# Expert gates as three bf16 parts on 96 rows, spread by one bf16 product each, in the last experts' stage

### Which function is being tuned?

```python
# x: (224 tokens of this core, 128), E = 8 experts, 256 hidden
xn = layernorm(layernorm(x)) * gamma + beta
p = clip(softmax(clip(xn @ router_w.T)), 1e-8, 1)
gate = p where p is one of the two largest of its token, else 0     # (tokens, 8)
for e in range(8):
    xe = gate[:, e] * xn
    g, u = split(xe @ gate_up_w[e].T)
    y += (silu(g) * u) @ down_w[e].T
x = x + y
```

### What was edited?

The gates are split into three bf16 parts on VectorE (copy, rest, copy, rest), at columns 0, 32 and 64 of a tile of 96 columns that GpSimd has zeroed. TensorE turns this tile by a bf16 product with a bf16 identity into 96 rows, which ScalarE copies as bf16. The selector has 96 rows, with ones in three of them for each expert, so that one bf16 product adds the three parts. GpSimd makes it with three selections of 32 rows where it was one of 8 rows. Two more filler products stand ahead of the turn.

```diff
-        gate_t = r.sb("gate_t", [E, NTOK])
-        pick = r.sb("pick", [E, E, 128])
+        gate_t = r.sb("gate_t", [96, NTOK], BF16)
+        pick = r.sb("pick", [96, E, 128], BF16)
+        parts, rest = r.sb("parts", [TT, NT, 96], BF16), r.sb("rest", [TT, NT, E])
+        turner = r.sb("turner", [TT, TT], BF16)
...
+                pool.wait_ge(router.ordered, 2)
+                nc.gpsimd.memset(parts[:, :, :], 0.0).then_inc(zeroed, 1)
+                nc.gpsimd.tensor_copy(turner[:, :], ident[0:TT, 0:TT]).then_inc(zeroed, 1)
                 nc.gpsimd.memset(pick[:, :, :], 1.0).then_inc(picked, 1)
-                pool.wait_ge(picked, 1)
-                nc.gpsimd.affine_select(out=pick[:, :, :], in_=pick[:, :, :], compare_op=ALU.is_equal, fill=0.0,
-                                        base=0, pattern=[[-1, E], [0, 128]], channel_multiplier=1)\
-                    .then_inc(picked, 1)
+
+                for k in range(3):
+                    pool.wait_ge(picked, k + 1)
+                    rows = pick[32 * k:32 * k + 32, :, :]
+                    nc.gpsimd.affine_select(out=rows, in_=rows, compare_op=ALU.is_equal, fill=0.0,
+                                            base=0, pattern=[[-1, E], [0, 128]], channel_multiplier=1)\
+                        .then_inc(picked, 1)
...
-                norm.keep_clock(y_ps, 17)
-                router.turn(pe, ident, turned_ps)
+                norm.keep_clock(y_ps, 19)
+                pe.wait_ge(zeroed, 2)
+                pe.wait_ge(split, 4)
+                for t in range(NT):
+                    mm = nc.tensor.matmul(turned_ps[0:96, TT * t:TT * t + TT], parts[:, t, :], turner[:, :],
+                                          start=True, stop=True)
+                mm.then_inc(turned, 1)
...
-                act.wait_ge(router.turned, 1)
-                nc.scalar.activation(gate_t[:, :], turned_ps[0:E, 0:NTOK], ACT.Copy).then_inc(gates_copied, 1)
+                act.wait_ge(turned, 1)
+                nc.scalar.activation(gate_t[:, :], turned_ps[0:96, 0:NTOK], ACT.Copy).then_inc(gates_copied, 1)
...
                 router.vector(dve, logit_ps)
+                dve.wait_ge(router.gates, 1)
+                dve.wait_ge(zeroed, 1)
+                p = router.p
+                nc.vector.tensor_copy(parts[:, :, 0:E], p[:, :, :]).then_inc(split, 1)
+                dve.wait_ge(split, 1)
+                nc.vector.tensor_tensor(rest[:, :, :], p[:, :, :], parts[:, :, 0:E], ALU.subtract).then_inc(split, 1)
+                dve.wait_ge(split, 2)
+                nc.vector.tensor_copy(parts[:, :, 32:32 + E], rest[:, :, :]).then_inc(split, 1)
+                dve.wait_ge(split, 3)
+                nc.vector.tensor_tensor(parts[:, :, 64:64 + E], rest[:, :, :], parts[:, :, 32:32 + E], ALU.subtract)\
+                    .then_inc(split, 1)
```

More of the change, by code:

```diff
@@ L395, in silu_experts @@
         mean_ps, var_ps, logit_ps, turned_ps = g_ps[0], g_ps[1], u_ps[0], u_ps[1]
-        (picked, gates_copied, normed, gate_ready, xe_ready, g_ready, u_ready, silu_done, h_ready, h_used, added) = (
-            r.sem(s) for s in ("picked", "gates_copied", "normed", "gate_ready", "xe_ready", "g_ready", "u_ready",
+        (picked, zeroed, split, turned, gates_copied, normed, gate_ready, xe_ready, g_ready, u_ready, silu_done, h_ready, h_used, added) = (
+            r.sem(s) for s in ("picked", "zeroed", "split", "parts_turned", "gates_copied", "normed", "gate_ready", "xe_ready", "g_ready", "u_ready",
                                "silu_done", "h_ready", "h_used", "added"))
@@ L453, in down @@
                             .then_inc(h_used, 1)
-                pe.wait_ge(picked, 2)
+                pe.wait_ge(picked, 4)
                 pe.wait_ge(gates_copied, 1)
```

### What did one profiled run look like?

One profiled execution on the slowest core, in us unless ns is written; L12 is line 12 of the kernel. 1 busy time (PEld: TensorE's weight loads), 2 busy tenths in 40 slices (PEclk: granted clock), 3 DMA queues, 4 the chain that ended last, 5 costly groups with the idle time before them and its releaser, 6 DMA issues. The chain is left out here.

```text
span 491.2 us, 9132 instructions; the slowest of 8 cores (487.0 to 491.2 us)
## 1 busy us (share of the span) xinstructions
PE 450.1 (92%) x3106; PEld 303.8 (62%) x3106; DVE 327.0 (67%) x748; ACT 244.6 (50%) x478; POOL 153.7 (31%) x277
## 2 busy tenths in 40 slices
PE   9699977999999969987578999999999999997996
PEld 8366664899999869976455544443434343335885
DVE  5678927999899527725589677777778787303432
ACT  4799830444433526625491354566556445562221
POOL 1074500877777331312086441111111111111000
PEclk9989999999999998989779999999999999998899
DMA  7850012333000039543500505003610410000800
GB/s 134 289 152 4 0 45 72 113 114 108 28 1 1 1 59 294 110 113 80 118 17 1 118 11 118 2 2 65 147 34 1 104 25 3 1 1 10 249 1 9
DMA packets 21240, 33.86 MB, mean 69 GB/s; under 512 B 5417, under 2 KB 13150, under 8 KB 21194
## 3 DMA queue, kind: packets, MB, share of 16 engines
q1 hardware_dynamic: 20794, 32.44, 25.4%
q0 software_dynamic: 400, 0.84, 0.8%
HBM read 20.50 MB, written 0.11 MB: 42 GB/s over the span
## 5 line engine op out<-in xcount | busy, mean ns | idle before, releaser
L1977 ACT ACTIVATE cross_p<-cross_s_ps 125x896 f32<-125x896 f32 x96 | 88.1, 917 | 87.6 <-PE cross_s_ps L1896 87.6
L2031 DVE TENSOR_TENSOR cross_top<-cross_a_ps,cross_top 125x448 f32<-125x448 f32 x158 | 91.1, 618 | 31.4 <-PE cross_a_ps L1852 30.9
L1509 POOL TENSOR_TENSOR cross_ring<-cross_ring,cross_shift 125x224 f32<-125x224 f32 x87 | 63.8, 768 | 29.2 <-ACT cross_shift L1483 18.5
L1999 POOL COPY cross_v<-all_v 125x64 f32<-125x64 f32 x96 | 22.7, 237 | 140.2 <-PE cross_o_ps L1915 140.2
L1451 PE MATMUL cross_o_ps<-cross_ctx_n,cross_ring 125*112 125x129 f32 x384 | 57.1, 276 | 0.7 <-ACT cross_ring L1494 0.7
L1915 PE MATMUL cross_o_ps<-cross_p,cross_v 125*20 125x224 f32 x768 | 55.2, 360 | 0.7 <-ACT cross_p L1977 0.7
L1451 PEld LDWEIGHTS cross_o_ps<-cross_ctx_n,cross_ring 125*112 125x112 f32 x384 | 52.2, 176 | 3.7 <-ACT cross_ring L1494 1.4
L1896 PE MATMUL cross_s_ps<-cross_s_x,all_k_both 128*128 128x448 bf16 x192 | 53.0, 358 | 0.0
L1416 PE MATMUL cross_s_ps<-cross_q,context_ctx_t 128*125 128x224 f32 x192 | 51.5, 358 | 1.5 <-PEq L31 1.5
L1896 PE MATMUL cross_s_ps<-cross_s_y,keys_k_y 128*128 128x448 bf16 x192 | 52.0, 352 | 0.0
L1852 PE MATMUL cross_a_ps<-cross_s_y,keys_k_y 128*128 128x448 bf16 x174 | 48.4, 355 | 2.3 <-DVE cross_s_y L2014 1.9
(11 more groups left out here) (346 smaller groups left out, 764.9 us busy)
## 6 DMA issues: line engine op xcount, KB each, us to landing
experts_w<-in_L_ffn_W SPq DMA_DIRECT2D x8, 512.0 KB, 9.3
cross_ctx_n<-in_ctx_n SPq DMA_DIRECT2D x4, 750.0 KB
all_k_both<-keys_k_hi SPq DMA_DIRECT2D x32, 93.8 KB
all_k_both<-keys_k_mid SPq DMA_DIRECT2D x32, 93.8 KB
cross_mask<-in_mask SPq DMA_DIRECT2D x4, 656.2 KB
keys_k_y<-all_hidden SPq DMA_DIRECT2D x4, 656.2 KB
context_ctx_t<-in_ctx_t SPq DMA_DIRECT2D x3, 750.0 KB, 10.0
experts_gu<-in_L_ffn_gate_up_w SPq DMA_DIRECT2D x4, 512.0 KB
```

The lines of the kernel that those rows point to most:

```text
L1509: nc.gpsimd.tensor_tensor(ring[:, m % RING, :], ring[:, m % RING, :], shift[m // KT % 2][:, :], ALU.add).then_inc(shifted_p, 1)
L1977: nc.scalar.activation(p[m % NP][:, :, :], s_ps[0:KP, GU * (m % 2):GU * (m % 2) + GU, 0:GQ], ACT.Exp)\
L1999: nc.gpsimd.tensor_copy(v_1[:, m % NV, :, 0:DH], keys.v[:, n // 2, t, first:first + HU * DH] .rearrange("p (h c) -> p h c", h=HU)).then_in ...
L2031: nc.vector.tensor_tensor(top[n % 2][:, k, :], bank, top[n % 2][:, k, :], ALU.max)\
```

### How fast was the old version?

| | before |
|---|---|
| median of 3 runs | 496.53 us (496.47 to 496.83) |
| profiled execution, its own time | 492.9 us |
| span of its slowest core (core 0) | 491.2 us |
| spans of the 8 cores | 487.0 to 491.2 us |
| granted TensorE clock, mean of core 0 | 0.969 |
| busy over the span | PE 92%, DVE 67%, ACT 50%, POOL 31% |
| last block, first product to last operation | 451.3 to 487.4 us |

### What was predicted before the run?

From the first expert to the last, TensorE was taken to bound the kernel. Six spreads save 4.0 us, less 0.6 us lost ahead of the experts: 496.5 - 3.4 = 493.1 us, range 492.3 to 494.2 us.

### Faster or slower?

The edit saved 0.87% of the run time.

The changed kernel took 491.94 us (median of 9 runs, 490.13 to 493.83) against 496.53 us before. The ratio is 0.9913, with a 95% interval of 0.989 to 0.9935: 4.3 us faster, 3.2 to 5.5 us by the interval.

A forecast was written before the change was run, and what follows sets the result against it.

The forecast's parts named there:

- main term: Stretch of the experts: six spreads costing 0.76 us each would cost 0.095 us, saving 4.0 us.
- The twin: First block: bf16 product, 96-row selector, 228 columns, between fp32 products; 0.095 us each, no gap behind, taken as new cost.
- VectorE and ScalarE keep up: Experts: both should keep up with shorter spreads, since the chain is on TensorE where no spread stands too.
- The step that failed: Ahead of the experts: GpSimd's three selections end well before 462 and meet VectorE only where fillers cover it.
- net loss of 0.6 us: Ahead of the experts: turn ends some 0.9 us later, first spread gives back about 0.3 us.
- forecast of 3.4 us: Whole kernel: 4.0 us saved by six spreads less 0.6 us lost ahead of the experts, giving 493.1 us.
- The other side: Experts' first eight microseconds or so: longer TensorE idle lowers the clock, some 4 us more, 497.6 us; chance of slower 0.03.

The follow-up runs named there:

- second profile: Profile of the changed kernel, unedited, run again beside the other experiments; stretch of the experts 19.12 or 19.13 us, slowest core's span 488.25 us.
- second comparison: The changed kernel, no edit, run again against the kernel before on one chip: 490.10 us (median of 11) against 493.20 us, ratio 0.9929 (0.9911 to 0.9947).
- first comparison: The changed kernel against the kernel before, the original measurement: 491.94 us (median of 9) against 496.53 us, ratio 0.9913 (0.989 to 0.9935).

### Why was the prediction right in its main term and wrong in its size?

**The main cause.** The gain is the six spreads that stand between other products of the experts, where the chain of waits never leaves TensorE. The stretch of the experts fell from 23.05 to 19.13 us, by 3.92 us; the forecast's 4.0 us, six spreads that cost 0.76 us each (0.57 for the spread, 0.19 added to the products behind it) and would cost 0.095, was right within 0.1 us. Four kernels split it. They are the kernel before, the changed one, the changed one in fp32, and the changed one with its product on rows 0 to 7 alone; one core of the last, whose clock fell in the stretch, is left out.

| stretch of the experts | spread on 8 rows | spread on 96 rows |
|---|---|---|
| fp32 | 23.05 us (before) | 20.72 us |
| bf16 | 20.81 us | 19.13 us (changed) |

In fp32 the rows alone are worth 2.33 us, 0.39 us a spread (in bf16 1.68 us, 0.28 a spread): the small selector's weight load (0.19 us) can't be hidden behind the product ahead of it, nor the next full load (0.19 us) behind the spread. At 96 rows the type alone is worth 1.59 us, 0.27 us a spread: 0.38 us of product become 0.10 us. The page TensorEngine Tiling (Array Packing) of the Trainium skill, section Key Properties, says that changing the tiling mode drains TensorE, and its section Available Configurations has 32-row and 64-row modes beside the full one; that 8 rows show bare loads and 96 rows none agrees with it, while no run here tried the row counts between or shows the drain itself.

**The twin was good evidence.** The forecast took the cost of the new product from another block, where two products of 96 rows in bf16 between fp32 ones took 0.19 us. In place they took 0.10 us each, with 0.77 us behind.

**VectorE and ScalarE keep up.** Forecast, and so it was: after the first product up of the changed kernel, every piece of the chain of waits up to the last operation is TensorE's.

**The step that failed: GpSimd's selections.** Ahead of the experts the forecast had a net loss of 0.6 us: four more steps on VectorE and an uncovered turn, less a shorter first spread. That part measured 0.5 us: with GpSimd's new work alone the way from the block's first product to the first product up took 11.95 us on the quicker cores and 12.39 us on the slower ones, and with the whole change 12.44 and 12.89 us. What failed is the sentence that GpSimd's three selections meet VectorE only where fillers (TensorE's idle-time products) cover it, which put the collision at nothing. With GpSimd's new work alone it cost 0.6 to 0.7 us on the quicker cores (11.95 us against 11.26 and 11.33 on cores of before with nearly the same course of the clock) and 0.5 us on the slower ones (12.39 against 11.87). The forecast was read from core 0 of one execution, where TensorE's clock stayed at its lower level (0.50) until the end of the norm and the fillers lasted long. VectorE's timeline of the changed kernel, in its second profile, on core 1, whose clock rose to 1.00 some 1.6 us before the norm ended:

```profile
452.68 0.48 DVE L104 SCALAR_TENSOR_TENSOR experts_xn<-experts_xn,all_gamma,all_inv 128x224 f32<-128x224 f32 x1 [2.51 <-ACT all_inv L90]
453.19 1.05 DVE L500 TENSOR_SCALAR experts_xn<-experts_xn,all_beta 128x224 f32<-128x224 f32 x1
```

GpSimd's three selections on that core:

```profile
450.67 3.43 POOL L422 TENSOR_SCALAR_AFFINE_SELECT experts_pick<-experts_pick 32x1024 bf16<-32x1024 bf16 x3
```

The step by beta took 1.05 us in place of 0.34 and ended 0.14 us after the selections did (454.24 against 454.10). The page SBUF — State Buffer of the Trainium skill, section Who interferes with whom, says that VectorE and GpSimd share one pair of ports which an instruction holds as a whole, so that the other waits; the step's end just behind the selection's agrees with that. On the cores whose clock stayed low all through the norm it came out the other way. In the kernel before, the single selection had met the square of the tokens there (1.22 us on core 0, where TensorE's weight loads waited 0.3 us for it); the changed kernel's later selections leave that step at 0.39 us and meet the scaling by gamma (1.14 us) instead, where fillers do cover it. On core 7, at 0.50 until just before the logits in both kernels, these start 6.27 us after the first product in place of 6.45. The whole last block so gained 2.7 us on the quickest cores (34.25 to 31.57), 3.6 us on those with the low clock (35.68 to 32.03 and 35.77 to 32.16), and 2.9 us on the mean. The forecast of 3.4 us lies between, and that it comes near the 3.5 us of the second comparison is in part luck: it left out a cost that most cores pay.

**The range was built on the block alone, and why the time fell below it stays open.** The failed step can't be the reason, as on most cores it makes the gain smaller than forecast. The first comparison shows 4.3 us by ratio and 4.6 us by medians, the second one, of the same two kernels, 3.5 us by ratio and 3.1 us by medians, with 3.2 us on the slowest core. What the first has beyond that isn't explained: its interval reaches down to 3.2 us, the changed kernel's runs scatter over 3.7 us (490.13 to 493.83), of which the last block, 31.57 to 32.16 us on all cores of two profiles, can account for 0.6 us, and no profile exists of an execution of the kernel before that took as long as those of that comparison. A lower end of 492.3 us left only 0.8 us below the forecast for a scatter of that size.

**The other side.** The forecast's way to a slower kernel was a fall of the clock at the start of the experts, after the longer idle time, for some 4 us (which from 493.1 us ends at 497.1, not at the 497.6 us it gave). In the changed kernel the clock did not fall: it was granted at 1.00 in the whole stretch of the experts on all cores of two profiles. It can fall there, though. With the product on rows 0 to 7 alone and the same idle time ahead, one core of eight went from 1.00 to 0.50 for some three microseconds soon after the first product up, and its stretch took 22.39 us in place of 20.81, 1.6 us more. What made it fall is not shown, as the seven others kept 1.00.

### What carries over to other kernels?

A small product between full ones costs more than its columns: compare the piece behind it, and the gap ahead of its weight load, with the same pieces where no small product stands. Here padding the contraction from 8 to 96 rows, with nothing else changed in the stretch, took away 0.39 us each time, and going from fp32 to bf16 parts another 0.27 us. Before GpSimd is given more work beside a dependent chain of VectorE, look at every core, not at the slowest alone: filler products that cover a collision at the lower clock don't at the higher one.

### What did the runs show of the hardware that was not expected?

The bare time ahead of a product of few rows is its own weight load and depends on the type (0.10 us in bf16, 0.19 us in fp32); that behind it is the next full load (0.19 us) whatever the small product's type. And VectorE's step with a single tile from SBUF, the chip's on-chip memory, and a scalar per partition (the addition of beta) was held up by GpSimd's selection as well, 1.05 us in place of 0.34, not only steps that read two tiles from SBUF (the scaling by gamma, up to 1.18 us in place of 0.45, and the square of the tokens, up to 1.22 in place of 0.39).
